# First operand rows copied inside SBUF, a second bank for late key features, and constant products moved to the chunk ends

### What is the reference?

```python
x = x + attn(layernorm(x)); x = x + xattn(layernorm(x), ctx, ctx); x = x + ffn(layernorm(x))
# attn: 512 tokens, 16 heads of 16, 24 random features, window of 128
q_prime, q_ls = _sb_features(q, proj, is_query=True)
k_prime, k_ls = _sb_features(k, proj, is_query=False)
global_out_cumsum = jnp.einsum('bhnm,bhnm->bhn', q_prime, jnp.cumsum(k_prime, axis=-2))
kv = jnp.cumsum(k_prime[..., :, :, None] * v[..., :, None, :], axis=-3)
global_out = jnp.einsum('bhlm,bhlmd->bhld', q_prime, kv)
g_scores = jnp.einsum('bhmd,bhnd->bhmn', q_prime, k_prime) * SCALE + mask
global_qk = jnp.where(g_scores <= 0, 0.0, g_scores)
l_scores = jnp.einsum('bhmd,bhnd->bhmn', q, k) * SCALE + mask
QK_lse = logsumexp(l_scores, axis=-1, keepdims=True)
...
local_score = jax.nn.softmax(l_scores - log_norm, axis=-1) - global_qk * g_prime_scale
out = jnp.einsum('bhmn,bhnd->bhmd', local_score, v) + global_out * g_prime_scale
# ffn: 8 experts of 256 -> 1024 -> 256 on every token, weighted by sigmoid gates over 0.5
```

### What was edited?

For chunks 0 and 1 the score rows, and for chunk 0 the feature rows, no longer go through DRAM: each half of a stack is filled by copies from SBUF to SBUF, three rows of blocks for queries and three for keys (6 transfers in place of 4, and no store). The feature stacks use 24 instead of 32 partitions a part. Before ScalarE writes the features of chunk 1 into the buffer, it waits for the copies out of it instead of the store. Late key features are turned into bank C0 instead of E. At the starts of chunk 1 and of the last step of chunk 3 a bank is opened early, and its constant products (6 and 8) stand ahead of the step's scores; 8 ahead of the first score of chunk 1 are dropped, those ahead of the first feature product go from 10 to 3, and 5 and 6 are added ahead of a turn and the first expert product, whose bank is opened ahead of its waits. Some ScalarE work is reordered, the far keys' product goes ahead of a turn, and a temporary of the denominator has another order in memory.

```diff
 QROWS = 80
-FROWS = 3 * MP
+FROWS = 3 * M
 NH = 4
...
 AHEAD = 2
+
+OPENED = {(1, 0): (1, 1), (NT - 1, HP - 1): (NT - 1, HP - 3)}
 LN2_STEP = 6
...
                 scored.append((("sg", d, u), "B%d" % (u % 2)))
-            turned = [(("pT", c, s - 2), "C%d" % (s % 2))] if 2 <= s < HP + 2 else []
+            turned = [(("pT", c, s - 2), "C%d" % (s % 2))] if 2 <= s < HP + 2 and (c, s - 2) not in OPENED.values() else []
+            if (c, s) in OPENED:
+                d, u = OPENED[c, s]
+                g.append((("pT", d, u), "C%d" % (u % 2)))
             if s == 4:
...
             g.extend(scored + turned if s < HP else turned + scored)
+            if s == 0 and c >= 2:
+                g.append((("kv", c), "E"))
             if s == 0 and c:
...
                 g.extend([(("x2T", 0), "A0"), (("x2T", 1), "A1")])
-            if s == 0 and c >= 2:
-                g.append((("kv", c), "E"))
             if s == AHEAD and c >= 2:
...
             if s >= HP:
-                g.extend(((("qfT", "kfT")[w], d), "E") for d, w in features_of_step(c, s))
+                g.extend(((("qfT", "kfT")[w], d), ("E", "C0")[w]) for d, w in features_of_step(c, s))
             if s == 4 and c:
...
 
-FILLERS = {("x1T", 0): 5, ("s", 1, 0): 8, ("sg", 0, 0): 10, ("s", 2, 0): 8, ("sg", 1, 0): 6, ("sg", 2, 0): 6, ("sg", NT - 1, HP - 1): 6, ("pT", NT - 1, HP - 1): 8,
-           ("x2T", NT - 2): 16, ("x2T", NT - 1): 16, ("x3T", 0): 28, ("rowT", 1): 13, ("x3T", 2): 13}
+FILLERS = {("x1T", 0): 5, ("sg", 0, 0): 3, ("s", 2, 0): 8, ("sg", 1, 0): 6, ("sg", 2, 0): 6, ("pT", 1, 1): 6, ("pT", NT - 1, HP - 3): 8, ("pT", NT - 1, HP - 1): 8,
+           ("x2T", NT - 2): 16, ("x2T", NT - 1): 16, ("x3T", 0): 28, ("x3T", 1): 5, ("up", 0): 6, ("rowT", 1): 13, ("x3T", 2): 13}
 
...
     qk_dram = nc.dram_tensor("qk_dram", [NT, 4, 2, P, P], F32, kind="Internal").ap()
-    f_dram = nc.dram_tensor("f_dram", [NT, 2, NHALF, 2, P, NG // 2, P], F32, kind="Internal").ap()
+    f_dram = nc.dram_tensor("f_dram", [NT, 2, NHALF, 2, M * HG, NG // 2, P], F32, kind="Internal").ap()
 
...
         rs = sb("rs", [P, 2, H])
-        ut = sb("ut", [P, NG, M, HG])
+        ut = sb("ut", [P, NG, HG, M])
         kvs = sb("kvs", [P, NG, HG * DH])
...
                 for half in range(NHALF):
-                    eng.wait_ge(f_stored[half], 32 * NT)
+                    eng.wait_ge(f_stored[half], 32 * (NT - 1))
                 wait_full(eng, "pv", NT - 1)
...
 
-                if half == 0:
+                if half == 0 and c >= EARLY:
                     sp.wait_ge(qk_stored[c], 16)
+                if half == 0 and c < EARLY:
+                    wait_evac(sp, "qkT", c)
                 if c:
...
                 hs = slice(HP * half, HP * (half + 1))
+                if c < EARLY:
+                    for dst, j, parts_ in ((qs[:, hs, :], half, (0, 1, 0)), (ks[:, c % 2, hs, :], 2 + half, (0, 0, 1))):
+                        for r, s in enumerate(parts_):
+                            sp.dma_start(dst[DH * r:DH * (r + 1), :, :].bitcast(F32), qkhl_of[c][:, j, s, :].bitcast(F32))\
+                              .then_inc(qs_loaded[half], 16)
+                    return
                 for dst, j, pair, single in ((qs[:, hs, :], half, 0, 2), (ks[:, c % 2, hs, :], 2 + half, 1, 0)):
...
                         sp.dma_start(f_dram[c, w, half, :, :, :, :].rearrange("s p g n -> p s (g n)"),
-                                     fhl[:, w, half, :, :, :].rearrange("p s g n -> p s (g n)").bitcast(F32))\
+                                     fhl[0:M * HG, w, half, :, :, :].rearrange("p s g n -> p s (g n)").bitcast(F32))\
                           .then_inc(f_stored[half], 16)
...
 
-                sp.wait_ge(f_stored[half], 32 * (c + 1))
-                if c:
-                    wait_full(sp, "sg", c - 1, H // 4 * (half + 1) - 1)
                 hs = slice(HP * half, HP * (half + 1))
+                if c == 0:
+                    wait_evac(sp, "kfT", 0)
+                    for w, dst, parts_ in ((0, qfs[:, hs, :], (0, 1, 0)), (1, kfs[:, 0, hs, :], (0, 0, 1))):
+                        for r, s in enumerate(parts_):
+                            sp.dma_start(dst[M * r:M * (r + 1), :, :].bitcast(F32),
+                                         fhl[0:M * HG, w, half, s, :, :].rearrange("p g n -> p (g n)").bitcast(F32))\
+                              .then_inc(fs_loaded[half], 16)
+                    return
+                sp.wait_ge(f_stored[half], 32 * c)
+                wait_full(sp, "sg", c - 1, H // 4 * (half + 1) - 1)
                 for w, dst, pair, single in ((0, qfs[:, hs, :], 0, 2), (1, kfs[:, c % 2, hs, :], 1, 0)):
-                    both, high = dst[MP * pair:MP * (pair + 2), :, :], dst[MP * single:MP * (single + 1), :, :]
-                    src = f_dram[c, w, half, :, :, :, :].rearrange("s (m h) g n -> (s m) (h g n)", m=MP)
+                    both, high = dst[M * pair:M * (pair + 2), :, :], dst[M * single:M * (single + 1), :, :]
+                    src = f_dram[c, w, half, :, :, :, :].rearrange("s (m h) g n -> (s m) (h g n)", m=M)
                     sp.dma_start(both.bitcast(F32), src).then_inc(fs_loaded[half], 16)
-                    sp.dma_start(high.bitcast(F32), src[0:MP, :]).then_inc(fs_loaded[half], 16)
+                    sp.dma_start(high.bitcast(F32), src[0:M, :]).then_inc(fs_loaded[half], 16)
 
...
             for t in range(NT):
+                if t == 0:
+                    sp.wait_ge(stacks_cleared, 2)
+                    load_dots(0, 0)
+                    load_dots(0, 1)
+                if t < EARLY:
+                    continue
                 wait_evac(sp, "qkT", t)
...
                              qkhl_of[t].rearrange("p j s n -> p (j s) n").bitcast(F32)).then_inc(qk_stored[t], 16)
-                if t == 1:
-                    sp.wait_ge(stacks_cleared, 2)
-                    load_dots(0, 0)
-                    load_dots(0, 1)
 
...
             sp.dma_start(ctx_t, ctx[0, :, :].rearrange("(t p) d -> p t d", p=P)).then_inc(ctxt_loaded, 16)
-            store_features(0)
+            load_features(0, 0)
             load_dots(1, 0)
-            load_features(0, 0)
             load_features(0, 1)
...
                     for half in range(NHALF):
-                        act.wait_ge(f_stored[half], 32 * c)
+                        if c == 1:
+                            act.wait_ge(fs_loaded[half], 96)
+                        else:
+                            act.wait_ge(f_stored[half], 32 * (c - 1))
                 if w == 0 and c >= 2:
...
             copy_xT("x1T", xT_n, 2)
-            squares(1)
             qk_high(0)
             copy_xT("x1T", xT_n, 3)
+            squares(1)
             act.wait_ge(masks_drawn, 1)
...
             nc.scalar.activation(wgh[:, :, :], wg_sb[:, :, :], ACT.Copy).then_inc(gate_high, 1)
+            qk_high(2)
             squares(3)
-            qk_high(2)
             qk_high(3)
...
                 wait_full(dve, "u", c)
-                nc.vector.tensor_tensor(ut[:, :, :, :], by_head(bank("u", c)[:, :]), qf[:, c, :, 0:M, :], ALU.mult).then_inc(evac_of("u", c), 1)
+                nc.vector.tensor_tensor(ut[:, :, :, :].rearrange("p g h m -> p g m h"), by_head(bank("u", c)[:, :]), qf[:, c, :, 0:M, :], ALU.mult).then_inc(evac_of("u", c), 1)
                 wait_evac(dve, "u", c)
-                nc.vector.tensor_reduce(per_head(gsum[:, :]), ut[:, :, :, :].rearrange("p g m h -> p g h m"), AX.X, ALU.add)
+                nc.vector.tensor_reduce(per_head(gsum[:, :]), ut[:, :, :, :], AX.X, ALU.add)
 
...
                 if u % (H // 4) == 0:
-                    pe.wait_ge(qs_loaded[u // (H // 4)], 64 * (c + 1))
+                    pe.wait_ge(qs_loaded[u // (H // 4)], 96 * min(c + 1, EARLY) + 64 * max(c + 1 - EARLY, 0))
                 nc.tensor.matmul(dst[:, :], identr[:, :],
...
                 if u % (H // 4) == 0:
-                    pe.wait_ge(fs_loaded[u // (H // 4)], 64 * (c + 1))
+                    pe.wait_ge(fs_loaded[u // (H // 4)], 96 + 64 * c)
                 for i in range(2):
...
             def turn_probs(c, u):
-                dst = begin("pT", c, u)
+                dst = bank("pT", c, u) if (c, u) in OPENED.values() else begin("pT", c, u)
                 pe.wait_ge(p_ready, c * HP + u + 1)
...
                 e, first, chunks = UNITS[u]
+                dst = begin("up", n)
                 if j == 0:
...
                         wait_evac(pe, "x3T", t)
-                dst = begin("up", n)
                 tokens = slice(first * P, (first + chunks) * P)
...
                 for s in range(STEPS):
+                    if (c, s) in OPENED:
+                        begin("pT", *OPENED[c, s])
                     if s < HP:
...
                         all_scores(c, s)
+                    if s == 0 and c >= 2:
+                        far_keys(c)
                     if s == 0 and c:
...
                         turn_x2(1)
```

(2 more changed lines are left out.)

### What does the profiler show before the change?

The page is one execution under the profiler, slowest core; times in us unless marked ns, Lnnn a source line. Parts: engine busy times, 40 slices in busy tenths (PEclk is TensorE's granted clock), DMA queues, the critical chain, the costliest instruction groups (busy, mean ns, idle before and its releaser), DMA issues.

```text
span 389.7 us, 6432 instructions; the slowest of 8 cores (381.6 to 389.7 us)
## 1 busy us (share of the span) xinstructions
PE 356.4 (91%) x2355; PEld 303.0 (78%) x2355; DVE 228.9 (59%) x498; ACT 206.6 (53%) x455; POOL 95.6 (25%) x134
## 2 busy tenths in 40 slices
PE   6986769789797879988999999999999999999996
PEld 4574657676675658877999899989899898988985
DVE  5588963587676682686566445564644626464423
ACT  4535765465664434314834446765666656566432
POOL 8512832065265352753721000000000000000000
PEclk9999995969999988998999999999999999999999
DMA  6485997574579110321210001533140423300001
GB/s 137 69 190 155 206 202 174 121 183 121 145 200 240 60 56 2 102 62 54 59 51 3 2 0 56 153 118 108 57 152 11 140 77 108 109 1 2 1 2 54
DMA packets 30737, 36.42 MB, mean 93 GB/s; under 512 B 7401, under 2 KB 26097, under 8 KB 30706
## 3 DMA queue, kind: packets, MB, share of 16 engines
q1 hardware_dynamic: 29872, 34.96, 34.6%
q10 hardware_dynamic: 834, 1.05, 1.0%
HBM read 29.19 MB, written 6.82 MB: 92 GB/s over the span
## 4 chain that ended last, share of the span: by engine, by line
PE 68%; DVE 11%; DMA 6%; ACT 4%; SPq 4%; issue 3%; POOL 3%; POOLq 0%; DVEq 0%
PE bankA L1794 10%; PE bankB L1814 7%; PE bankB L1794 7%; PE bankC L1814 6%; PE bankC L1794 6%; PE bankE L1814 4%; PE bankD L1814 4%; DMA split<-f_dram 3%; PE bankC L1595 2%; DMA split<-qk_dram 2%; PE bankD L1705 2%; DMA f_dram<-split 2%; PE bankD L1606 1%; PE bankB L1518 1%; PE bankE L1560 1%
## 5 line engine op out<-in xcount | busy, mean ns | idle before, releaser
L1468 DVE TENSOR_TENSOR hidr<-kf,hidr 128x512 fp32r<-128x512 f32 x64 | 44.9, 701 | 86.9 <-ACT kf L1022 86.8
L759 POOL TENSOR_TENSOR E<-E,GP 128x512 f32<-128x512 f32 (+1 forms) x32 | 37.3, 1170 | 57.7 <-DVE GP L1177 57.4
L1794 PE MATMUL bankA<-qkhl,split 128*128 128x512 f32 (+1 forms) x192 | 44.0, 367 | 0.0
L1020 ACT ACTIVATE hidr<-bankA,b1p 128x512 fp32r<-128x512 f32 (+1 forms) x32 | 20.3, 635 | 37.3 <-PE bankA L1794 37.3
L992 ACT ACTIVATE GP<-bankC 128x512 f32<-128x512 f32 (+1 forms) x32 | 17.5, 546 | 33.6 <-PE bankC L1595 33.4
L1794 PEld LDWEIGHTS bankA<-qkhl,split 128*128 128x128 f32 x192 | 31.3, 189 | 4.9 <-issue 0.3
L1814 PEld LDWEIGHTS bankB<-split,hidr 128*128 128x128 f32 x240 | 32.0, 189 | 3.4 <-DVE hidr L1468 1.4
L1814 PE MATMUL bankB<-split,hidr 128*128 128x256 f32 x240 | 33.9, 282 | 0.7 <-DVE hidr L1468 0.7
L1814 PE MATMUL bankC<-split,hidr 128*128 128x256 f32 x240 | 33.9, 282 | 0.0
L1814 PEld LDWEIGHTS bankC<-split,hidr 128*128 128x128 f32 x240 | 31.0, 191 | 0.1
L1794 PE MATMUL bankB<-qkhl,split 128*128 128x256 f32 (+1 forms) x144 | 29.8, 351 | 1.1 <-DVE qkhl L1308 1.1
(11 more groups left out here) (320 smaller groups left out, 740.5 us busy)
## 6 DMA issues: line engine op xcount, KB each, us to landing
wraw<-in_w SPq DMA_DIRECT2D x16, 512.0 KB, 3.8
f_dram<-split SPq DMA_DIRECT2D x16, 256.0 KB, 5.1
split<-f_dram SPq DMA_DIRECT2D x16, 256.0 KB, 4.3
qk_tm<-in_w SPq DMA_DIRECT2D x8, 512.0 KB, 3.4
wqkv_sb<-in_w SPq DMA_DIRECT2D x8, 512.0 KB, 3.9
split<-qk_dram SPq DMA_DIRECT2D x16, 128.0 KB, 3.6
split<-f_dram SPq DMA_DIRECT2D x16, 128.0 KB, 4.6
qk_dram<-qkhl SPq DMA_DIRECT2D x2, 512.0 KB, 4.5
```

Of the source, the lines that this page charges most:

```text
L759: nc.gpsimd.tensor_tensor(e, e, GW[:, u % 2, :, 0:slots(c), :], ALU.add).then_inc(p_ready, 1)
L1020: nc.scalar.activation(hidr[:, n % RING, 0, i * w:(i + 1) * w], bank("up", n)[:, i * w:(i + 1) * w], ACT.Relu, bias=b1p[:, e, k:k + 1])
L1468: nc.vector.tensor_tensor(hidr[:, n % RING, 1, :], hid[:, n % RING, :], hidr[:, n % RING, 0, :].bitcast(F32), ALU.subtract).then_inc(hid_s ...
L1794: ins = nc.tensor.matmul(dst[:, o:o + chunks * P], w1p[e % 2][w][:, c, k * P:(k + 1) * P], x3[s][:, c, tokens], start=m == 0, stop=m == le ...
```

### How fast was the old version?

| | us |
|---|---|
| time, median of 3 runs (lowest, highest) | 391.74 (385.52, 391.88) |
| time of the profiled execution | 391.6 |
| its span on the slowest core (core 5; clock 0.964) | 389.7 |
| span of the quickest core (core 7; clock 0.977) | 381.6 |
| TensorE busy, products | 356.4 (91% of the span) |
| VectorE, ScalarE, GpSimd busy | 228.9, 206.6, 95.6 |
| 220 to 389 us: TensorE busy, clock | 165.85 of 169.00, 1.00 |

### Faster or slower?

Slower: a run takes 0.57% more time than it did.

The changed kernel takes 391.75 us (median of 20 runs) against 391.15 us for the kernel before, measured beside it; the ratio is 1.0057, with a 95% interval of 1.0033 to 1.0081. The forecast 10 us did not come; the kernel is slower, by 0.6 us going by the medians and by about 2.2 us (0.57%) going by the ratio.

A forecast was written before the change was run, and what follows sets the result against it. Bound by the order in which rows reach the operand stacks: 2.34 us wait, 1.5 constant products, 3.5 clock, up to 1.13 bank C0, about 1 steadier clock, 0.5 fillers sum to 10, giving 382 from 391.74; 8 in 10 between 374 and 389.

The forecast's parts named there:

- Score rows of chunk 1 should be there before 53 us.: Chunk 1 start: stacks filled from SBUF without the store bring these rows earlier, removing TensorE's 2.34 us wait at 57.88.
- The wait of ScalarE, counted as 1.4 us: Feature buffer refill: 15 dropped constant products save 2.9 us, 1.5 counted, because ScalarE must wait for all copies out.
- The way to a slower kernel that the prediction named: Chunk 0: 18 copies issue until 49, last lands at 57, ScalarE held from 51; 396 us with the clock falling.
- The clock, 3.5 us from 58 to 70: TensorE, 58 to 70 us: 12.00 us at clock 0.58 hold 7.0 of work; 3.5 counted back, softmax then setting pace.
- Bank C0 and the steadier clock in chunk 1, 1.13 and about 1 us: Bank C0 saves up to 1.13 us, the wait for bank E; steadier clock from 76 to 88 us, about 1.
- The later constant products, 0.5 us gained: Constant products added at later places as fillers: 0.5 us gained.

### Why was the prediction wrong?

The main cause: the copies from SBUF to SBUF take the round trip through DRAM away and put a longer time in the queue's issue in its place. Before ScalarE may refill the feature buffer it must wait for all 12 copies out of it, and with the 6 score copies between them 18 are issued one after the other, from 38.56 to 52.4 us. ScalarE stood idle for 7.32 us and TensorE, behind it, for 5.78 us. Given a second feature buffer, which takes that wait away and leaves the copies as they are, the kernel took 387.18 us in place of 391.75: 4.6 us, more than the whole loss. Beyond that wait the forecast failed in the score rows of chunk 1, which came no sooner than before.

- **"Score rows of chunk 1 should be there before 53 us."** This step failed, and with it the 2.34 us that it was to win. It took a copy's issue to cost about what a load's did (0.57 us) and counted the missing store, 6.27 us from issue to landing, as won. But the queue did not stand still for that store: before, it went on with loads of score rows and of the first half's feature rows, and stood waiting for stored rows only from 45.49 to 46.41 us, 0.92 us, and for 0.26 us ahead of 43.20. The sync engine's timeline before:

```profile
43.20 0.48 SPq L571 DMA_DIRECT2D split<-f_dram  x1
...
44.92 0.57 SPq L572 DMA_DIRECT2D split<-f_dram  x1
46.41 0.47 SPq L571 DMA_DIRECT2D split<-f_dram  x1
```

  The issue of the direct copies took longer, and there were more of them. Times of one issue in ns (min/median/max) before and after, by line of the sync engine:

```profile
L571 SPq DMA_DIRECT2D split<-f_dram x16: 460/508/814, 43.2 to 119.8; - x16
...
L549 SPq DMA_DIRECT2D split<-qk_dram x16: 303/417/598, 23.1 to 93.6; - x16
```
```profile
L582 SPq DMA_DIRECT2D split<-split x12: 771/772/898, 38.6 to 51.6; - x12
...
L557 SPq DMA_DIRECT2D split<-qkhl x24: 577/583/622, 17.9 to 55.6; - x24
```

  Features: 772 ns in place of 508 (and 568 for the smaller loads, on the line behind); scores: 583 ns in place of 417; and 6 transfers a half in place of 4. The last score copies of chunk 1 left the queue at 56.17 us, later than the last such load of before (issued by 50.50, landed at 57.75). With the second buffer they landed at about 57.8 and TensorE waited 3.12 us for them, where before it had waited 2.34. Nothing was won there. With these six copies left out (their products take old rows) the time fell from 387.18 to 384.52. Nor is a gain of the direct score copies to be seen elsewhere: with the features of chunk 0 through DRAM and the score rows still copied directly the kernel took 387.18 us, with all rows through DRAM and only the banks and the constant products changed 387.49.

- **The wait of ScalarE, counted as 1.4 us** (2.9 us of constant products saved, of which 1.5 were entered). The mechanism was seen; this term of the sum was mis-sized: it cost about 4.6 us of the time by the run with the second buffer. With the features of chunk 0 alone sent through DRAM again it was also gone, at the same 387.18 us.

- **The way to a slower kernel that the prediction named** (18 copies in a row hold up ScalarE, and with it chunk 0) is what happened, but the forecast counted on the other outcome: 0.55 for a gain of over 2%, while 396 us, 1.1% slower, stood unnamed among the 0.39 for "within 2%". Its size was too high, for two errors that went against each other: the 18 issues ended at 52.39 us and not at 49, and the last copy landed 2.80 us after its issue began and not after the 7.67 of a loaded queue. ScalarE so went on at 54.5 us in place of 57. The banks and constant products gave some of the time back besides.

- **The clock, 3.5 us from 58 to 70.** Mostly not come; the idle time ahead of it had grown rather than gone. On the slowest core the granted clock there was 0.81 in place of 0.58, with a wait of 5.78 us just before; on five of the eight cores 0.55 to 0.57 was granted from 56 to 70 us, most of it half speed (1.2 GHz), behind a like wait (5.69 to 5.84 us). Before, four cores kept 1.00 in that stretch. Without the wait of 3.12 us, in the run that leaves the last six score copies out, seven of eight had 0.97 to 1.00.

- **Bank C0 and the steadier clock in chunk 1, 1.13 and about 1 us.** Right in kind, and about the right size: from the third to the fourth turn of key features 22.3 us in place of 24.6, the clock from 76 to 88 us 1.00 in place of 0.72. With bank C0, the far keys' order, the banks opened early and the added constant products alone, and all rows through DRAM, the kernel took 387.49 us against 390.02 before.

- **The later constant products, 0.5 us gained.** Wrong in sign, by the traces: from the last turn of the attention to the first expert product 23.35 us in place of 22.73, and from there to the end 214.3 in place of 212.6 on the slowest cores. What differs there is where the clock falls. Before, six of eight cores had 0.66 in the first 5 us from the first expert product on, and all eight took 212.3 to 212.8 us to the end. After, six had 0.66 in the next 5 us instead and took 213.9 to 214.8; the two without it took 212.5 and 212.6. Without the 11 constant products added there five cores had 0.66 to 0.68 in the first 5 us again (212.6 to 213.2 us to the end) and three 0.66 in the next (214.1 to 214.6). That kernel took 390.54 us, 1.2 less, but the intervals of the two ratios overlap, so a gain in time is not shown.

The Trainium skill, in DMA: Bandwidth & Descriptors, section Anatomy of one DMA, says of transfers that GpSimd issues that "the fixed cost is dominated by completion latency, not setup latency". The copies here are issued by the sync engine; for one of them the trace has the same order of sizes: of the 2.80 us from the start of its issue to its landing, 0.77 were issue. In a run of 18 in one queue the landings overlap and the issues don't, and the 13.8 us of the run (38.56 to 52.39) are issue but for short gaps.

What stays open: why the clock falls on some cores and not on others in the same kernel, and at one place or the next. The wait just before does not settle it. Before, the four cores that had waited for rows 1.71 to 2.42 us had 0.63 to 0.67 from 56 to 70 us, and the four whose waits were at most 1.26 us had 1.00; but with the second buffer four cores had 0.88 and one 0.63 behind waits of 2.99 to 3.12 us. In the expert stage this is worth 1.6 us: from the first expert product to the end it is 212.5 us on one core of the changed kernel and 214.1 on another, whose clock from 180 to 200 us is 0.91.

### What carries over to other kernels?

Before transfers through DRAM are replaced by copies inside SBUF, count how many issues of one queue stand ahead of the last row that is needed, and multiply by the issue time of that shape: 24 direct copies took 17.6 us (38.56 to 56.17), where 20 transfers through DRAM, with stores and waits, took 12.0 (38.53 to 50.50). A direct copy also moves the release of its source buffer: whoever refills that buffer now waits for the last copy out of it, not for a store near the head of the queue. A second buffer took that wait away here. The copies that release the buffer could also go first in the queue's order, ahead of the score copies between them; that was not run.

### What did the runs show of the hardware?

The issue time did not follow the bytes of a copy: 772 ns for 96 KB and 583 ns for 64 KB inside SBUF, against 508 ns for a load of 256 KB from DRAM and 568 for one of 128 KB. What in the shape or the memories sets it was not separated. The transfers themselves were quick, 2.6 us to landing in the median for the score copies, and the DMA engines were far from full in that stretch. Traffic of 38 to 57 us, before and then after (queue: packets, MB, share of 16 engines):

```profile
q1 hardware_dynamic: 2157, 3.65, 97.8%
```
```profile
q1 hardware_dynamic: 2952, 1.94, 36.5%
```

The change took the engines' load from 97.8% to 36.5% of that stretch and the rows still came later: what limited them had moved from the engines to the queue that feeds them.
